# Pair products of a recommendation tower: two batch rows on a bank's partitions, one product instruction a step

**Trace summary.** One profiled execution on the slowest core, in us unless ns is written; L12 is line 12 of the kernel. 1 busy time (PEld: TensorE's weight loads), 2 busy tenths in 40 slices (PEclk: granted clock), 3 DMA queues, 4 the chain that ended last, 5 costly groups with the idle time before them and its releaser, 6 DMA issues.

```text
span 646.6 us, 25166 instructions
## 1 busy us (share of the span) xinstructions
PE 617.0 (95%) x10858; PEld 346.9 (54%) x10858; DVE 576.0 (89%) x961; ACT 494.2 (76%) x1068; POOL 218.6 (34%) x215
## 2 busy tenths in 40 slices
PE   7898988989999999999999999999999999999997
PEld 5353534544555555545555655544555566656565
DVE  5478678888999999999999999999999999999864
ACT  3576766877898877688898877688999987788741
POOL 7477577445522333323331333313300012101010
PEclk9899999999999999999999999999999999999999
DMA  3212121111516011600007111510005011501040
GB/s 94 56 42 75 34 80 29 28 27 25 24 21 34 19 35 30 28 15 19 15 21 34 24 27 31 31 18 14 4 3 17 7 19 18 19 12 18 8 27 7
DMA packets 69681, 17.66 MB, mean 27 GB/s; under 512 B 65521, under 2 KB 66817, under 8 KB 69570
## 3 DMA queue, kind: packets, MB, share of 16 engines
q1 hardware_dynamic: 63122, 6.79, 13.8%
q0 software_dynamic: 4256, 8.68, 6.1%
q10 hardware_dynamic: 2192, 0.57, 0.4%
HBM read 14.10 MB, written 1.92 MB: 25 GB/s over the span
## 4 chain that ended last, share of the span: by engine, by line
PE 72%; DVE 16%; ACT 5%; issue 4%; DMA 2%; POOL 1%; ACTq 0%; POOLq 0%
PE x_ps L575 58%; DVE inner L905 9%; PE s_ps L604 5%; DVE fm L919 4%; ACT rel L838 4%; PE s_ps L596 3%; PE m_ps L655 3%; PE m_ps L647 1%; DVE attn_out L1016 1%; DVE pooled L1009 1%; ACT rel L835 1%; DMA band_scratch<-late_attn 1%; POOL rows L469 0%; DMA idx_in<-in_ids 0%; PE m_ps L714 0%
## 5 line engine op out<-in xcount | busy, mean ns | idle before, releaser
L575 PE MATMUL x_ps<-inner,attn_w_t 128*32 128x264 f32 x8192 | 500.1, 390 | 22.1 <-issue 7.8
L838 ACT ACTIVATE rel<-x_ps,shift,size 128x264 f32<-128x264 f32 x808 | 390.9, 581 | 87.3 <-PE x_ps L575 78.3
L575 PEld LDWEIGHTS x_ps<-inner,attn_w_t 128*32 128x32 f32 x8192 | 248.2, 110 | 242.2 <-ACT rel L838 63.7
L905 DVE TENSOR_TENSOR inner<-e_t 128x1056 f32<-128x1056 f32 x256 | 314.5, 1269 | 7.8 <-PE x_ps L575 7.7
L469 POOL DMA_INDIRECT rows<-in_table,idx x128 | 149.1, 1165 | 241.6 <-PE s_ps L604 175.5
L919 DVE SCALAR_TENSOR_TENSOR fm<-rel,turn_sign 128x264 f32<-128x264 f32 x404 | 188.4, 511 | 32.0 <-ACT rel L838 26.9
L835 ACT ACTIVATE rel<-x_ps,ab 128x264 f32<-128x264 f32 x216 | 90.1, 490 | 37.6 <-PE x_ps L575 34.3
L497 POOL TENSOR_TENSOR band<-band 128x192 f32<-128x192 f32 (+2 forms) x39 | 30.2, 774 | 116.8 <-DMA band<-band_scratch 116.3
L604 PE MATMUL s_ps<-fm,diag 128*32 128x264 f32 x808 | 65.5, 389 | 0.0
L604 PEld LDWEIGHTS s_ps<-fm,diag 128*32 128x32 f32 x808 | 27.3, 111 | 18.9 <-issue 0.9
L487 POOL COPY e_t<-e_t 128x256 f32<-128x256 f32 x30 | 25.9, 888 | 20.0 <-ACT e_t L851 13.9
(11 more groups left out here) (91 smaller groups left out, 136.3 us busy)
## 6 DMA issues: line engine op xcount, KB each, us to landing
band<-band_scratch SPq DMA_DIRECT2D x128, 18.4 KB
rows<-in_table,idx POOLq DMA_INDIRECT x128, 2.8
band_scratch<-attn SPq DMA_DIRECT2D x16, 64.0 KB
band_scratch<-rows SPq DMA_DIRECT2D x1, 784.0 KB, 3.8
w<-in_W_top ACTq DMA_DIRECT2D x2, 256.0 KB
w<-in_W_top SPq DMA_DIRECT2D x1, 512.0 KB
gnn_h<-in_gnn_halves SPq DMA_DIRECT2D x1, 384.0 KB
band<-band_scratch SPq DMA_DIRECT2D x24, 12.2 KB
```

The costliest lines, as they stand in the source:

```text
L575: mm = pe.matmul(strip(x_ps[:, bank, 0:HALF], c), weights, inner[:, slot, h if FULL[n] else c // 2, q, :], start=True, stop=True)
L838: act.activation(rel[:, n % 2, q, h, :], x_ps[:, 2 * (q % 2) + h, 0:HALF], ACT.Relu, bias=shift[:, h, b:b + 1], scale=size[:, h, b:b + 1]) ...
L905: dve.tensor_tensor(inner[:, n % 2, h, :, :].rearrange("p q (i k) -> p q i k", k=HALF_HOPS), flat(e, at, [[P * WIDE, P], [WIDE, QUADS], [1 ...
```

**Timings so far.**

| what | us |
|---|---|
| median of 3 executions | 649.73 (646.27 to 650.43) |
| the profiled execution, its own time | 648.49 |
| its span in the profile | 646.6 |
| PE busy in the span | 617.0 (95%) |
| DVE busy | 576.0 (89%) |
| ACT busy | 494.2 (76%) |
| POOL busy | 218.6 (34%) |
| from 200 to 300 us: PE, DVE, ACT busy | 98.69, 97.92, 80.08 |
| groups that PE, DVE and ACT spend most on | pair products 500.1; products 314.5, additions 188.4; relus 390.9 and 90.1 |

**Computes.**

```python
row, col = np.triu_indices(33, k=1)
inner = x[:, row] * x[:, col]                                  # (512, 528, 128)
fm = jax.nn.relu(jnp.einsum('bpd,ad->bpa', inner, attn_W) + attn_b)
scores = jnp.einsum('ba,bpa->bp', gnn_feature, fm)
attn = jax.nn.softmax(scores, axis=1)
attn_output = jnp.einsum('bp,bpd->bd', attn, inner) * 100.0
z = jnp.concatenate([gnn_feature, attn_output], axis=1)
h = jnp.concatenate([z, r_gnn_feature], axis=1)
h = jnp.maximum(h @ W_top1 + b_top1, 0.0)
h = jnp.maximum(h @ W_top2 + b_top2, 0.0)
y = h @ W_top3
```

**Patch.** A half of the partitions now holds one batch row of a pair of rows, where it held one half of the pairs. A turn's bank holds, for two batch rows and one half of the pairs (h), 64 of the 128 channels (p). The relu of a turn takes the size and shift of 64 channels of both rows, and the addition joins the two channel halves of two rows and all 528 pairs in one instruction of 528 columns; a step has two of them, where it had four of 264.

`inner` holds the 16 distances of a field together, so the products of a step are one instruction of 2112 columns in place of two of 1056, and PE reads its 264 columns from it as 33 runs of 8 elements, 16 apart. The turns go through the halves of the pairs outermost, so the additions wait for the sixth and the eighth relu of the step; they waited for the second, fourth, sixth and eighth.

Whole steps use the same layout and the same scaled relus as plain ones: they multiply with `diag` twice, and `window` is gone. There are 10 of them in place of 27. The order of the score rows changes with the layout: the two rows of softmax statistics that belong together lie 32 partitions apart, and four copies of 32 partitions exchange them where one shuffle did. The bands are stored in 8 transfers a stage instead of 4. Sizes, shifts and signs of the first tile are taken before the first steps.

```diff
-FULL_AT = ((0, 1, 2, 9, 15, 17, 25, 28),
-           (1, 12, 16, 17, 25, 28),
-           (1, 12, 16, 17, 25, 28),
-           (1, 13, 16, 17, 25, 28, 31))
+FULL_AT = ((0, 1, 17),
+           (1, 17),
+           (1, 17),
+           (1, 17, 25, 31))
 
 
 def is_full(n):
@@ -122,7 +121,10 @@
 
 FULL = tuple(is_full(n) for n in range(STEPS * TILES))
 FULL_STEPS = tuple(n for n in range(STEPS * TILES) if FULL[n])
-WINDOW = 2 * 32 - 1
+PAIR_ROWS = 2
+DUOS = QUADS // PAIR_ROWS
+HALVES = BATCH // PAIR_ROWS
+TILE_DUOS = P // PAIR_ROWS
...
-        inner = sb("inner", [P, 2, SIDES, QUADS, HALF])
-        rel = sb("rel", [P, 2, QUADS, SIDES, HALF])
-        fm = sb("fm", [P, 2, QUADS, HALF])
+        inner = sb("inner", [P, 2, QUADS, FIELDS, HOPS])
+        rel = sb("rel", [P, 2, DUOS, SIDES, SIDES, HALF])
+        fm = sb("fm", [P, 2, DUOS, SIDES, HALF])
         gnn_t = sb("gnn_t", [P, BATCH])
-        gnn_h = sb("gnn_h", [P, SIDES, BATCH])
-        size = sb("size", [P, SIDES, BATCH])
-        shift = sb("shift", [P, SIDES, BATCH])
-        signs = sb("signs", [P, BATCH, SIDES])
-        turn_sign = sb("turn_sign", [P, BATCH])
-        side = sb("side", [P, SIDES])
-        diag = sb("diag", [P, REGION, QUADS, 32])
-        window = sb("window", [P, 2, QUADS, WINDOW])
+        gnn_h = sb("gnn_h", [P, SIDES, HALVES])
+        size = sb("size", [P, SIDES, HALVES])
+        shift = sb("shift", [P, SIDES, HALVES])
+        signs = sb("signs", [P, HALVES, SIDES, PAIR_ROWS])
+        turn_sign = sb("turn_sign", [P, HALVES])
+        side = sb("side", [P, PAIR_ROWS])
+        diag = sb("diag", [P, REGION, DUOS, SIDES, 32])
...
-            return REGION_ROWS * (g // REGION) + REGION * r + g % REGION
+            return REGION_ROWS * (g // REGION) + 32 * (r // PAIR_ROWS) + PAIR_ROWS * (g % REGION) + r % PAIR_ROWS
...
-            for h in range(SIDES):
-                store_main(queue, REGION_ROWS * r, attn[h:P:SIDES, r, :], h, REGION_ROWS, band_stored)
-            for h in range(SIDES):
-                store_turned_around(queue, REGION_ROWS * r, attn[h:P:SIDES, r, :], h, REGION_ROWS, band_stored)
+            for store in (store_main, store_turned_around):
+                for a in range(DUOS):
+                    for h in range(SIDES):
+                        at = 32 * (SIDES * a + h)
+                        store(queue, REGION_ROWS * r + 32 * a, attn[at:at + 32, r, :], h, 32, band_stored)
...
             def pair_products(n):
 
                 slot = n % 2
-                pe.wait_ge(inner_ready, SIDES * n + SIDES)
-                for q in range(QUADS):
-                    for h in range(SIDES):
-                        bank = 2 * (q % 2) + h
-
-                        if n == 0 and q == 1:
-                            pe.wait_ge(gnn_layer_read, C1)
-                        elif n > 0 or q >= 2:
-                            pe.wait_ge(rel_ready, ROUNDS * n + (2 * q + h - 3))
-                        for c in range(STRIPS):
-                            weights = strip_of(attn_w_t, c if FULL[n] else 2 * h + c % 2)
-                            mm = pe.matmul(strip(x_ps[:, bank, 0:HALF], c), weights,
-                                           inner[:, slot, h if FULL[n] else c // 2, q, :], start=True, stop=True)
-                        mm.then_inc(x_ready, 1)
+                pe.wait_ge(inner_ready, n + 1)
+                for h in range(SIDES):
+                    for a in range(DUOS):
+                        for p in range(SIDES):
+                            turn = 4 * h + 2 * a + p
+                            if n == 0 and turn == 2:
+                                pe.wait_ge(gnn_layer_read, C1)
+                            elif n > 0 or turn >= 4:
+                                pe.wait_ge(rel_ready, ROUNDS * n + turn - 3)
+                            for c in range(STRIPS):
+                                mm = pe.matmul(strip(x_ps[:, 2 * a + p, 0:HALF], c).rearrange("o (i k) -> o i k", k=HALF_HOPS), strip_of(attn_w_t, 2 * p + c % 2),
+                                               inner[:, slot, PAIR_ROWS * a + c // 2, :, HALF_HOPS * h:HALF_HOPS * (h + 1)], start=True, stop=True)
+                            mm.then_inc(x_ready, 1)
 
             def scores(n):
 
                 t, m = divmod(n, STEPS)
-                r, at = m // REGION, SIDES * (m % REGION)
+                r = m // REGION
                 late = t == LAST and m >= LATE_M
                 if t > 0 and m % REGION == 0:
                     pe.wait_ge(exp_done, 2 * t + r - 1)
@@ -587,22 +590,22 @@
                     pe.wait_ge(exp_done, OPEN_STAGE + 1)
                 if n == 0:
                     pe.wait_ge(gnn_layer_read, 2)
+                pe.wait_ge(diag_ready, n // 4 + 1)
                 if FULL[n]:
                     pe.wait_ge(rel_ready, ROUNDS * n + ROUNDS)
-                    pe.wait_ge(window_ready, full_through(n))
-                    slot = (full_through(n) - 1) % 2
-                    for h in range(SIDES):
-                        for q in range(QUADS):
-                            mm = pe.matmul(s_ps[32 * q:32 * q + 32, r, 0:HALF],
-                                           window[:, slot, q, 31 - at - h:63 - at - h], rel[:, n % 2, q, h, :],
-                                           start=m % REGION == 0 and h == 0, stop=n + 1 in STAGE_END and h == SIDES - 1,
+                    for p in range(SIDES):
+                        for a in range(DUOS):
+                            for h in range(SIDES):
+                                mm = pe.matmul(strip(s_ps[:, r, 0:HALF], SIDES * a + h), diag[:, m % REGION, a, p, :],
+                                               rel[:, n % 2, a, p, h, :], start=m % REGION == 0 and p == 0,
+                                               stop=n + 1 in STAGE_END and p == SIDES - 1, skip_group_check=late)
+                else:
+                    pe.wait_ge(fm_ready, DUOS * halved_through(n))
+                    for a in range(DUOS):
+                        for h in range(SIDES):
+                            mm = pe.matmul(strip(s_ps[:, r, 0:HALF], SIDES * a + h), diag[:, m % REGION, a, 0, :],
+                                           fm[:, n % 2, a, h, :], start=m % REGION == 0, stop=n + 1 in STAGE_END,
                                            skip_group_check=late)
-                else:
-                    pe.wait_ge(fm_ready, QUADS * halved_through(n))
-                    pe.wait_ge(diag_ready, n // 4 + 1)
-                    for q in range(QUADS):
-                        mm = pe.matmul(s_ps[32 * q:32 * q + 32, r, 0:HALF], diag[:, m % REGION, q, :], fm[:, n % 2, q, :],
-                                       start=m % REGION == 0, stop=n + 1 in STAGE_END, skip_group_check=late)
                 mm.then_inc(scores_done, 1)
...
             def relus(n):
                 t, m = divmod(n, STEPS)
-                if n == OPENING_FULL:
-                    act.wait_ge(shift_ready, 1)
-                if t > 0 and m == 0:
+                if m == 0:
                     act.wait_ge(shift_ready, t + 1)
                 if n >= 2 and FULL[n - 2]:
                     act.wait_ge(scores_done, n - 1)
-                for q in range(QUADS):
-                    b = P * t + QUADS * m + q
-                    if n >= 2 and not FULL[n - 2]:
-                        act.wait_ge(fm_ready, QUADS * halved_through(n - 2) - QUADS + q + 1)
-                    for h in range(SIDES):
-                        act.wait_ge(x_ready, ROUNDS * n + (2 * q + h + 1))
-                        if FULL[n]:
-                            act.activation(rel[:, n % 2, q, h, :], x_ps[:, 2 * (q % 2) + h, 0:HALF], ACT.Relu,
-                                           bias=ab[:, SIDES:SIDES + 1]).then_inc(rel_ready, 1)
-                        else:
-                            act.activation(rel[:, n % 2, q, h, :], x_ps[:, 2 * (q % 2) + h, 0:HALF], ACT.Relu,
-                                           bias=shift[:, h, b:b + 1], scale=size[:, h, b:b + 1]).then_inc(rel_ready, 1)
-                    if t < LAST and m in COPIES and q == 1:
-                        copy_second_rows(t + 1, COPIES[m][1])
-                    if n - 1 in STAGE_END and q == (0 if STAGE_END[n - 1] == OPEN_STAGE else 1):
-                        exp_rows(STAGE_END[n - 1])
+                for h in range(SIDES):
+                    for a in range(DUOS):
+                        c = DUOS * n + a
+                        if h == 0 and n >= 2 and not FULL[n - 2]:
+                            act.wait_ge(fm_ready, DUOS * halved_through(n - 2) - DUOS + a + 1)
+                        for p in range(SIDES):
+                            act.wait_ge(x_ready, ROUNDS * n + (4 * h + 2 * a + p + 1))
+                            act.activation(rel[:, n % 2, a, p, h, :], x_ps[:, 2 * a + p, 0:HALF], ACT.Relu,
+                                           bias=shift[:, p, c:c + 1], scale=size[:, p, c:c + 1]).then_inc(rel_ready, 1)
```

(115 more changed lines are left out.)

27 lines of the change are left out of this document (5 added, 22 removed).

**Estimate beforehand.** The prediction took PE and DVE as both full mid-kernel, at 99% and 98%. It summed 649.7 - 7.5 (scores) - about 20 (friction) + 1.5 (copies and signs) = 624 us, range 611 to 640.

**Outcome.** Change in run time: -0.75%.

The change makes the kernel 0.75% faster: 644.42 us median (638.96 to 647.04, 24 runs) against 649.12 us (645.19 to 651.42, 24 runs), ratio 0.9925, interval 0.9903 to 0.9946. The forecast was 624 us, in a range of 611 to 640. (The ratios are computed from the single executions; they can differ by up to 0.003 from the ratio of the two medians.) The profiled execution took 646.53 us, its span is 644.3 us.

What follows compares the result with a forecast made beforehand.

Steps and rivals of the forecast that it cites:

- about 0.25 us a step, some 30 us in all, is PE held back by DVE: Mid-kernel steps: of 4.76 us a step against PE's own 4.01, about 0.25 us is PE waiting for DVE.
- about 20 of the 30 us of friction: Whole kernel: about 20 us of PE's 30 us of waiting for DVE was to go.
- DVE's saving: DVE's products and additions: plain step 3.8 us instead of 4.58; DVE loses about 59 of its 576 us.
- PE itself loses 7.5 us of scores, directly on the path: PE's scores: 17 whole steps turned plain save 0.44 us each, 7.5 us off the kernel's time.
- The strided reads: PE's pair products: runs of 8 read 10% slower add 45 us, kernel about 670 us; slower given 0.08.
- The relus: ACT's eight relus a step, 3.9 us, nearly as long as PE's step, were to cap the gain.
- The four copies: Exchanges between partitions, together with signs taken in the opening, were to cost 1 to 2 us.

Runs made afterwards that it cites:

- the kernel with two product instructions: Changed kernel with its product instruction cut into two of 1056 columns, two batch rows each; 662.26 us, ratio 1.0242 to the kernel before.

**Why the prediction was wrong.**

**The main cause.** The kernel works off 4 tiles (0 to 3) of 32 steps. Call the 93 steps from the first of tile 1 to step 29 of tile 3 its middle, and take the shortest period of each kind of step as the own work of PE (TensorE), what lies above it as waiting. In the middle of the kernel before, PE's own work is 411.6 of 426.2 us, 97%. So the cheaper instructions on DVE (VectorE) relieve a wait that hardly exists, and what the change takes from PE came back as waiting for DVE. Three measurements show it.

- With half of the product work left out of the kernel before, DVE's busy time falls from 576.0 to 453.8 us, the middle from 426.2 to 421.5 us, and the whole time from 653.63 to 651.13 us.
- The change takes 4.5 us of scores from PE in the middle and adds 5.3 us of waiting. With the same half of the products left out of both kernels, waiting is 9.9 us before and 10.5 us after, so nearly all of the added waiting goes away with DVE's work.
- A whole step gives PE eight score products instead of four and spares DVE its additions. In the changed layout 27 whole steps or 11 make no difference that can be measured: the middle takes 428.1 or 427.2 us.

**The step that failed: "about 0.25 us a step, some 30 us in all, is PE held back by DVE".** The prediction set a plain step of 4.01 us against an average of 4.76 us from 200 to 300 us and allowed 0.4 us for pooling and transposes and 0.1 for whole steps. For that window this is a good reading: the 20 periods that start in it average 4.73 us, of which 4.51 are PE's own work (a step with pooling takes 4.69 us, one with transposes 4.76 us, with nothing else in it) and 0.22 are waiting. Two things made from it were wrong. The window was taken for the kernel: in the middle PE waits 14.7 us, 0.16 us a step, and in the 29 steps of tile 3 only 1.7 us in all. And the waiting was put down to DVE, because two engines at 99% and 98% were read as two that hold each other: with half of the products left out, the same window still waits 0.19 us a step, and only 4.7 of the 14.7 us go. The rest is not DVE's; in pooling steps of tiles 1 and 2 the first relu of ACT (ScalarE) comes 1.3 us behind PE's first pair product instead of 0.75, and why it does stays open. Tile 0, where a step takes 5.3 us on average, did not get shorter either when the products were halved: 175.9 us against 169.4, at a slightly lower clock. So the term "about 20 of the 30 us of friction" was at most about 5 in the middle.

**DVE's saving was three times too large.** From 1269 ns a product and 511 ns an addition a plain step was to fall from 4.58 to 3.8 us. Instructions that follow each other overlap: two products of 1056 take 2.42 us together and not 2.54, four additions that wait for nothing 1.70 and not 2.04; the one product takes 2.35, two such additions of 528 take 1.44. That is 4.12 us against 3.79, 0.33 less instead of 0.78. Over the kernel, products and additions lost 18.9 us where 59 were forecast. Other work on DVE grew by 9.7 us (four copies where a shuffle was, `diag` copies of 334 ns against 224), so that DVE lost 9.2 us in all.

**"PE itself loses 7.5 us of scores, directly on the path": right as work (16 whole steps fewer at 0.445 us, 7.1 us), wrong as gain.** A whole step spares DVE its additions, and the 27 stood partly where DVE has other work: at ends of stages, at signs, in the pooling steps. Behind steps 12, 16 and 28 of tiles 1 and 2 and step 16 of tile 3, which had been whole, PE waited 0.2 us in all and waits 6.6 us now, 0.69 to 1.50 us each; elsewhere it waits about 1 us less. Waiting in the middle rose from 14.7 to 20.0 us while PE's work fell from 411.6 to 407.1. In the old layout the same cut of whole steps, down to 12, costs 11.8 us (665.38 us against 653.63 us), so the cheaper products and additions did matter in one way: they pay for the plain steps that replaced the whole ones.

**What does bring the 0.75%.** The single product instruction, put into the kernel before with nothing else, gives 639.84 us against 648.23 us, ratio 0.9901 (0.9869 to 0.9933). The rest of the change, layout, longer additions, fewer whole steps and copies, adds nothing to that that can be measured. In the traces the gain of the change lies ahead of tile 1 (tile 0 takes 162.6 us against 169.4) and not in the middle. A part of it can be the granted clock, which varies between executions of one kernel: the four executions with the single product had a mean clock of 0.997 to 1.000, those of the kernel before beside them 0.992 to 0.997, and the trace with the single product has no stretch at 1.2 GHz where that of the kernel before has three. The clock is not all of it. On that chip the changed kernel took 642.9 us on average at a mean clock of 0.995 and the kernel before 648.1 us at 0.995, and two traces with the same mean clock of 0.992 have tile 0 at 164.8 us (changed) and 169.4 us (before). For the single product alone one execution at 0.997 took 641.16 us, against 646.86 us on average for four of the kernel before at that clock. Why one product instruction shortens tile 0 by several us stays open.

**The strided reads**, named as the strongest danger, cost nothing: the pair products of a plain step take 3.56 us with runs of 8 as with contiguous columns. The relus, named as a cap, were none in plain steps, which still ran at 4.00 us. The four copies were put at 1 to 2 us together with the signs; a shuffle in their place shortened waits by 2.5 us in a trace, and the kernel with it was not faster (646.09 us against 642.46 us).

**What to carry to other kernels.**

Before a gain is forecast from a second engine's saving, write down what the first engine alone needs in each kind of step, from the shortest period of that kind, over the whole kernel and not in one window, and count only what lies above it. Then ask which engine that rest waits for; a busy share of 98% on the second engine does not make it that one, and a run with half of its work left out tells. Instructions that were placed to relieve an engine where it has extra work (here whole steps) must be taken out by place and not by number: average load fell, and the waits came back mostly in exactly those steps. Cost of instructions that run back to back is read from the duration of the pair in the timeline, since the mean of one counts their overlap twice.

**What the runs showed of the hardware.**

- POOL (GpSimd) stretches DVE. In the kernel with two product instructions, additions of 528 elements with both inputs in SBUF took a median of 768 ns, but 1038 ns over the 20 that POOL's own additions of 192 columns (0.55 us) overlapped by more than 0.2 us, and up to 1386 ns; a pair of them in the timeline took 2.05 us instead of 1.44. In the changed kernel, with one product instruction, 17 additions were overlapped so, with a median of 869 ns and at most 1054. All overlapped additions together grew by about 6 us in the first and 2 us in the second, so this is no more than 4 of the 19.8 us by which the kernel with two product instructions is slower, unless the delays cost more than they last; what makes the rest was not tried. The Trainium skill, page "SBUF — State Buffer", section "Who interferes with whom", says that a DVE instruction with two SBUF inputs contends with a GpSimd instruction that reads SBUF, and that the order of issue decides which of the two is blocked; the 0.61 us that the pair gained, against the 0.55 us of POOL's addition, agree with it, and the median gain of 0.27 us is less than such an addition lasts.
- In the opening, single stretches of the trace ran at the lower of the two clock levels. In the kernel before the granted clock was 0.50 of full speed, 1.2 GHz, from 64.4 to 67.6 us; in the 8.2 us ahead, at 1.00, PE had been busy for 6.37 us. From 100 to 600 us it was 1.00 in both kernels. So the first tile differs by several us between executions of one kernel (162.6 and 164.8 us in the two traces of the changed one), and a change of 1% can't be placed in it by one trace.
